# A decoder block's self-attention rewritten: one row-tiled matmul unit for the row maxima of four heads, and the sums of a step in one stretch

**Trace summary.** How to read it: one execution, slowest core, us unless ns; L and a number is a source line. 1 busy time by engine, 2 the same in 40 slices (tenths; PEclk the granted TensorE clock), 3 DMA queues, 4 the chain that set the end, 5 groups by cost and what they waited for, 6 DMA issues and landing times. The chain is left out here.

```text
span 3734.9 us, 60135 instructions
## 1 busy us (share of the span) xinstructions
PE 3288.0 (88%) x19584; PEld 1773.7 (47%) x19584; DVE 2166.2 (58%) x3505; ACT 1079.4 (29%) x2526; POOL 1064.7 (29%) x796
## 2 busy tenths in 40 slices
PE   7996999999999999999999767999999877666668
PEld 6884433333333333333333356777777633332345
DVE  4334978879797887979788644445445420000028
ACT  2221343433434343343434302222222201000113
POOL 0002635334363533536354202222222100000013
PEclk9996999999999999999999978999999998888879
DMA  3546011120111112011111251121121359999944
GB/s 136 191 153 196 24 35 47 32 58 15 48 44 37 47 32 58 15 47 44 36 49 30 75 219 47 57 70 57 56 65 61 101 219 378 409 408 408 408 169 160
DMA packets 208507, 442.76 MB, mean 119 GB/s; under 512 B 17736, under 2 KB 55842, under 8 KB 191634
## 3 DMA queue, kind: packets, MB, share of 16 engines
q1 hardware_dynamic: 198946, 428.46, 33.5%
q10 hardware_dynamic: 9328, 11.32, 0.9%
HBM read 350.23 MB, written 88.93 MB: 118 GB/s over the span
## 5 line engine op out<-in xcount | busy, mean ns | idle before, releaser
L666 ACT ACTIVATE B_e<-B_pS 128x512 f32<-128x512 f32 (+3 forms) x1288 | 654.3, 533 | 1111.1 <-PE B_pS L722 558.4
L578 DVE TENSOR_REDUCE B_mx<-B_pM 128x1 f32<-128x512 f32 (+3 forms) x1342 | 758.9, 601 | 216.2 <-PE B_pM L699 112.7
L631 DVE TENSOR_TENSOR B_em<-B_e,B_mask 128x512 f32<-128x512 f32 (+5 forms) x642 | 638.1, 1003 | 92.6 <-PE B_pD L741 73.7
L555 POOL TENSOR_TENSOR B_em<-B_e,B_mask 128x512 f32<-128x512 f32 (+1 forms) x321 | 423.3, 1321 | 816.5 <-PE B_pD L741 638.8
L696 PE MATMUL B_pM<-B_ks,B_qs 96*128 96x512 f32 (+3 forms) x1342 | 514.7, 447 | 46.6 <-DMA B_ks<-k_lo 25.0
L696 PEld LDWEIGHTS B_pM<-B_ks,B_qs 96*128 96x128 f32 x1342 | 238.4, 197 | 575.9 <-DVE B_mx L578 489.8
L719 PE MATMUL B_pS<-B_qs,B_ks 128*128 128x512 f32 (+3 forms) x1288 | 485.8, 413 | 22.2 <-issue 21.2
L741 PE MATMUL B_pN<-B_em,B_v 128*32 128x512 f32 (+3 forms) x2560 | 307.0, 552 | 33.1 <-DVE B_em L631 14.2
L719 PEld LDWEIGHTS B_pS<-B_qs,B_ks 128*128 128x128 f32 x1288 | 245.6, 196 | 181.8 <-ACT B_e L666 137.8
L741 PE MATMUL B_pD<-B_em,B_ones 128*32 128x512 f32 (+3 forms) x2560 | 303.0, 545 | 0.0
L741 PE MATMUL B_pD<-B_e,B_tiny 128*32 128x512 f32 (+3 forms) x2560 | 300.0, 541 | 0.0
(11 more groups left out here) (266 smaller groups left out, 4974.5 us busy)
## 6 DMA issues: line engine op xcount, KB each, us to landing
ring<-in_L_ffn_e_W_dram SPq DMA_DIRECT2D x128, 1024.0 KB, 17.0
ring<-in_L_ffn_e_Wg_dram SPq DMA_DIRECT2D x64, 1024.0 KB, 21.1
B_qs<-q_hi SPq DMA_DIRECT2D x72, 256.0 KB, 4.5
B_ks<-k_hi SPq DMA_DIRECT2D x72, 256.0 KB, 3.9
A_xin<-in_x_dram SPq DMA_DIRECT2D x10, 1024.0 KB, 13.3
B_qs<-q_lo SPq DMA_DIRECT2D x36, 256.0 KB, 4.5
B_ks<-k_lo SPq DMA_DIRECT2D x36, 256.0 KB, 4.7
B_v<-v_sc SPq DMA_DIRECT2D x36, 256.0 KB, 3.2
```

What stands on the lines that cost most here:

```text
L555: nc.gpsimd.tensor_tensor(em[:, f % SLOTS_EM, HPG - 1, w0:], e[:, f % SLOTS_E, HPG - 1, w0:], mask[:, HPG - 1, u0:u0 + BLK - w0], ALU.mult ...
L578: nc.vector.tensor_reduce(mx[:, h, qt, c:c + 1], pM[:, unit % MBANKS, 0:w], AX.X, ALU.max).then_inc(max_taken, 1)
L631: nc.vector.tensor_tensor(em[:, f % SLOTS_EM, hs, w0:], e[:, f % SLOTS_E, hs, w0:], mask[:, hs, u0:u0 + BLK - w0], ALU.mult).then_inc(mask ...
L666: nc.scalar.activation(e[:, f % SLOTS_E, h, w0:], pS[:, h % SBANKS, w0:], ACT.Exp, scale=SCALE).then_inc(exp_ready, 1)
```

**Timings so far.**

| what | us |
|---|---|
| median of three runs | 3739.71 |
| span of the profiled execution | 3734.9 |
| PE busy (88% of the span) | 3288.0 |
| DVE busy (58%) | 2166.2 |
| ACT busy (29%) | 1079.4 |
| POOL busy (29%) | 1064.7 |
| first and last start of the output division `B_ao` of the self-attention | 416.5 and 2135.6 |

**Task.**

```python
# B = 2, T = 2048, D = 512, H = 16 heads of DH = 32, R = 256
z = T * sigmoid(x.mean(axis=1) @ span_w + span_b)          # one span for each head
dist = clip(idx[:, None] - idx[None, :], 0.0, None)
scores = einsum('bhtd,bhsd->bhts', q, k) / sqrt(DH)
scores = where(causal, scores, NEG_INF)
attn = softmax(scores, axis=-1)                             # needs each row's maximum
mask = clip((R + z[:, :, None, None] - dist) / R, 0.0, 1.0)
attn = attn * mask
attn = attn / (attn.sum(axis=-1, keepdims=True) + 1e-08)
out = einsum('bhts,bhsd->bhtd', attn, v)
```

**Change tried.** The self-attention is written anew.

- Row maxima. Four heads' matmuls form one unit: each contracts the 32 rows of one head, the high parts of queries and keys alone, in a row tile of its own, and writes a bank of its own of the four banks of `pM`. The high parts lie in two new tiles `qh` and `kh`, loaded separately. VectorE reduces all four banks in one instruction. There are 40 units in a round, one in each step, 21 steps ahead of their use, and a unit waits until the one before it has been reduced. The maximum goes into the scores as one row in place of two.
- Sums. The three sums of a step follow each other without score matmuls between them, the plain denominator first; it waits for the exponentials alone.
- Mask product. VectorE takes two heads and GpSimd two. VectorE's mask is cut off at 1 in the product itself; VectorE makes the mask of the next round within the loop, and GpSimd makes masks before the loop only.
- Reciprocal. The 512 columns are inverted in two instructions of 256, in two steps. The numerator and the denominator are copied out at different places.

```diff
-    MROWS = 2 * HPG * NT
-    FILLS = (BPB - 1) * HPG
     ITS = B * HG
+    ROWS = HPG * NT
...
+FLAT = [(qb, kb) for qb in range(BPB) for kb in range(NT * (qb + 1))]
+ENDS = [NT * (qb + 1) * (qb + 2) // 2 - 1 for qb in range(BPB)]
+UNITS = [(qb, qt, c) for qb in range(BPB) for c in [qb] + list(range(qb)) for qt in range(NT)]
+EARLY = 21
+
+
+def unit_of(f):
+
+    return (f - EARLY, 1) if f >= EARLY else (f + STEPS - EARLY, 0)
...
+        qh = sb("B_qh", [P, BPB, BLK], F32R)
+        kh = sb("B_kh", [P, BPB, BLK], F32R)
...
         @block.gpsimd
...
+            pool.wait_ge(span_ready, 1)
+            for c in range(1, BPB):
+                t = slice(c * BLK, (c + 1) * BLK)
+                for h in range(HPG):
+                    then(pool.tensor_scalar(mask[:, h, t], ndist[:, t], 1.0, span[:, h:h + 1], ALU.mult, ALU.add))
+                    then(pool.tensor_scalar(mask[:, h, t], mask[:, h, t], 1.0, 0.0, ALU.min, ALU.max))
+                pool.sem_inc(mask_ready[c], 1)
+
+            def weigh(it, f):
+                w0, u0 = width(f), offset(f)
+                qb, kb = FLAT[f % STEPS]
+                if kb == 0:
+                    pool.wait_ge(mask_ready[qb], it + f // STEPS + 1)
+                pool.wait_ge(exp_ready, it * HPG * STEPS + HPG * (f + 1) + SBANKS)
+                pool.wait_ge(mixed, it * STEPS + STEPS + f + 1 - SLOTS_EM)
+                nc.gpsimd.tensor_tensor(em[:, f % SLOTS_EM, DVE_HEADS:, w0:], e[:, f % SLOTS_E, DVE_HEADS:, w0:],
+                                        mask[:, DVE_HEADS:, u0:u0 + BLK - w0], ALU.mult).then_inc(masked_last, 1)
+
+            def divide(it, qb):
+                n = it * BPB + qb
+                pool.wait_ge(inverse, n * 2 + 2)
+                pool.wait_ge(num_out, n + 2)
+                pool.wait_ge(stored, 16 * n)
+                nc.gpsimd.tensor_tensor(ao[:, :], sums[:, 0, :], sums[:, 1, :], ALU.mult).then_inc(out_ready, 1)
+
+            for f in range(2):
+                weigh(0, f)
             with pool.Fori(0, ITS) as it:
-                program(it, body)
+                for f in range(2, STEPS + 2):
+                    weigh(it, f)
+                    if f - 5 in ENDS:
+                        divide(it, block_end(f - 5))
+                divide(it, BPB - 1)

         @block.vector
...
-                        dve.wait_ge(max_ready, it * UNITS + unit + 1)
-                        nc.vector.tensor_reduce(mx[:, h, qt, c:c + 1], pM[:, unit % MBANKS, 0:w], AX.X, ALU.max).then_inc(max_taken, 1)
-                        unit += 1
...
-                        nc.vector.reciprocal(sums[:, 1, :], sums[:, 1, :]).then_inc(inverse, 1)
...
-                        hs = slice(2 * pair, min(2 * pair + 2, HPG - 1))
-                        dve.wait_ge(exp_ready, it * HPG * STEPS + HPG * f + hs.stop + SBANKS)
-                        if kb == 0 and qb > 0 and pair == 0:
-                            dve.wait_ge(mask_ready, it * FILLS + qb * HPG)
-                        if pair == 0:
-                            dve.wait_ge(mixed, it * STEPS + STEPS + f + 1 - SLOTS_EM)
-                        nc.vector.tensor_tensor(em[:, f % SLOTS_EM, hs, w0:], e[:, f % SLOTS_E, hs, w0:],
-                                                mask[:, hs, u0:u0 + BLK - w0], ALU.mult).then_inc(masked, 1)
...
+            def ramp(it, c, heads, final):
+
+                t = slice(c * BLK, (c + 1) * BLK)
+                for h in heads:
+                    last = nc.vector.tensor_scalar(mask[:, h, t], ndist[:, t], span[:, h:h + 1], 0.0, ALU.add, ALU.max)
+                cut = [h for h in heads if h >= DVE_HEADS]
+                if cut:
+                    ramps[0] += 1
+                    last.then_inc(ramp_step, 1)
+                    dve.wait_ge(ramp_step, it * RAMPS + ramps[0])
+                    carry(dve, dve_carried)
+                    last = nc.vector.tensor_scalar_min(mask[:, cut[0]:cut[-1] + 1, t], mask[:, cut[0]:cut[-1] + 1, t], 1.0)
+                if final:
+                    last.then_inc(mask_ready[c], 1)
...
+            def weigh(it, f):
+                w0, u0 = width(f), offset(f)
+                qb, kb = FLAT[f % STEPS]
+                if kb == 0:
+                    dve.wait_ge(mask_ready[qb], it + f // STEPS + 1)
+                dve.wait_ge(exp_ready, it * HPG * STEPS + HPG * f + DVE_HEADS + SBANKS)
+                dve.wait_ge(mixed, it * STEPS + STEPS + f + 1 - SLOTS_EM)
+                nc.vector.scalar_tensor_tensor(em[:, f % SLOTS_EM, 0:DVE_HEADS, w0:], mask[:, 0:DVE_HEADS, u0:u0 + BLK - w0], 1.0,
+                                               e[:, f % SLOTS_E, 0:DVE_HEADS, w0:], ALU.min, ALU.mult).then_inc(masked, 1)
+
+            def reduce_unit(it, n):
+                qb, qt, c = UNITS[n]
+                w = BLK if c < qb else (qt + 1) * P
+                dve.wait_ge(max_ready, it * STEPS + n + 1)
+                nc.vector.tensor_reduce(mx[:, :, qt, c], pM[:, :, 0:w], AX.X, ALU.max).then_inc(max_taken, 1)
+                if n in ENDS:
+                    dve.wait_ge(max_taken, it * STEPS + n + 1)
+                    nc.vector.tensor_reduce(mm[:, :].rearrange("p (h q) -> p h q", h=HPG), mx[:, :, :, 0:qb + 1],
+                                            AX.X, ALU.max, negate=True).then_inc(neg_ready, 1)
+
+            def take_turned(r):
+                dve.wait_ge(turned, r + 1)
+                at_least(dve, mrow_loaded, 16 * r)
+                nc.vector.tensor_copy(mrow[:, :], pM[0:ROWS, 0, 0:P]).then_inc(mrow_ready, 1)
+
+            def invert(it, qb, half):
+                dve.wait_ge(den_out, it * BPB + qb + 2)
+                at = slice(half * BLK // 2, (half + 1) * BLK // 2)
+                nc.vector.reciprocal(sums[:, 1, at], sums[:, 1, at]).then_inc(inverse, 1)
...
+            plan = {28 + NT * (BPB - 1 - c) + h + 1: (c, h) for c in range(BPB - 1, 0, -1) for h in range(HPG)}
+            plan[STEPS + 1] = plan.pop(STEPS)
             with dve.Fori(0, ITS) as it:
-                program(it, body, U0, R0)
+                for f in range(2, STEPS + 2):
+                    if f == 28:
+                        take_spans(it, (it + 1) % ITS * HPG, it + 2)
+                    if f == STEPS:
+                        dve.wait_ge(masked_last, it * STEPS + STEPS)
+                        carry(dve, dve_carried)
+                        ramp(it, 0, range(HPG), True)
+                    n, later = unit_of(f)
+                    if n == 0 or n - 1 in ENDS:
+                        take_turned(rows_before(it + later, n))
+                    weigh(it, f)
+                    if f - 3 in ENDS:
+                        invert(it, block_end(f - 3), 0)
+                    if f - 4 in ENDS:
+                        invert(it, block_end(f - 4), 1)
+                    reduce_unit(it + later, n)
+                    if f in plan:
+                        c, h = plan[f]
+                        if h == 0:
+                            dve.wait_ge(masked_last, it * STEPS + ENDS[BPB - 2] + NT * (BPB - c) + 1)
+                            carry(dve, dve_carried)
+                        ramp(it, c, [h], h == HPG - 1)
+                invert(it, BPB - 1, 0)
+                invert(it, BPB - 1, 1)

         @block.scalar
...
+            def take(it, qb, half):
+                n = it * BPB + qb
+                act.wait_ge(mixed, it * STEPS + STEPS + ENDS[qb] + 1)
+                if half:
+                    act.wait_ge(out_ready, n + 1)
+                    nc.scalar.activation(sums[:, 1, :], pD[:, :], ACT.Copy).then_inc(den_out, 1)
+                else:
+                    nc.scalar.activation(sums[:, 0, :], pN[:, :], ACT.Copy).then_inc(num_out, 1)

         @block.tensor
...
-                        _, qb, qt, h, c = s
-                        w = BLK if c < qb else (qt + 1) * P
-                        if (qt, h, c) == (0, 0, 0):
-
-                            n = 1 if isinstance(it, int) else it + 1 + next_group[qb]
-                            pe.wait_ge(chunk_loaded[qb], LOADS * n)
-                        pe.wait_ge(max_taken, it * UNITS + unit + 1)
-                        last = nc.tensor.matmul(pM[:, unit % MBANKS, 0:w], qs[0:3 * DH, qb, h, qt * P:(qt + 1) * P], ks[0:3 * DH, c, h, 0:w],
-                                                start=True, stop=(c < qb))
-                        if c == qb:
-                            last = nc.tensor.matmul(pM[:, unit % MBANKS, w - P:w], identb[:, :], later_k[:, :], start=False, stop=True)
-                        last.then_inc(max_ready, 1)
-                        unit += 1
...
+            def turn(r):
+                pe.wait_ge(neg_ready, r + 1)
+                nc.tensor.transpose(pM[0:ROWS, 0, 0:P], mm[:, :].bitcast(F32), ident[:, :]).then_inc(turned, 1)
+
+            def unit(it, n):
+                qb, qt, c = UNITS[n]
+                w = BLK if c < qb else (qt + 1) * P
+                if qt == 0 and c == qb:
```

(168 more changed lines are left out.)

245 lines of the change are left out of this document (61 added, 184 removed).

**Predicted.** TensorE was taken to bound the self-attention stage; 0.9 to 1.0 us less PE time a step, partly lost to waiting, gave about 0.85 us over 320 steps, 270 us off. Predicted 3470 us, range 3385 to 3580.

**Effect.** Run time went down by 5.9%.

The kernel after takes 3523.02 us (median of four runs, 3521.11 to 3523.37) against 3742.18 us before (four runs, among them the three given above): the ratio is 0.9414, 95% interval 0.94 to 0.9427, or 219 us fewer. The forecast was 3470 us with a range of 3385 to 3580.

The account below looks back on a forecast made before the run.

Parts of the forecast that it names:

- TensorE bounds the stage: In the self-attention stage, TensorE was said to be the limit: busy 1410.82 of 1500 us, against VectorE's 1219.67.
- it gains 0.85 us a step: Self-attention step: 0.9 to 1.0 us less PE time, not all arriving because of a 0.2 us wait; about 0.85 us.
- Its terms for the maxima: Maximum matmuls in a step: 1.1 to 1.2 us goes, one unit of four row tiles adds 0.3 to 0.5.
- those for the sums: Three sums a step: back to back 0.2 to 0.3 us less, against a 0.2 us wait for an exponential.
- the row tiles run side by side: Maximum unit: four row tiles run at once like the sums' column tiles, adding 0.3 to 0.5 us, causal bias included.
- the sums gain 0.2 to 0.3 us: Sums back to back: estimated 0.9 us each in place of 1.00, so 0.2 to 0.3 us less for three.
- VectorE fits under the step: VectorE's work a step: reduction 1.9, mask product 1.2, ramps and reciprocals 0.6, so 3.7 us, under the 4.6 us allowed.
- about 0.85 us a step, 320 steps: 270 us: Whole change: the saving in the self-attention loop, 0.85 us in each of 320 steps, comes to 270 us.
- The rival way to a slower kernel: Self-attention loop: row tiles run serially, reduction and mask products chain with TensorE, over 5.5 us a step, about 3780 us; slower 0.04.

**Why the prediction was right, and where it lost 50 us.**

**The cause.** The forecast was 3470 us and the kernel took 3523.02, where it had taken 3742.18. It is 219 us faster because TensorE, which bounds the self-attention, is busy for 0.84 us less in each of 320 steps (5.21 to 4.37 us), and all of it arrives (5.44 to 4.60 us a step): the stage between the first and last output division fell from 1719.1 to 1453.5 us. Against these 265.6 us stand 43.0 us that the head of the stage lost, and 8.9 us behind it. With the score matmuls put back between the sums and all else of the change kept, the stage takes 1574.9 us. So the row-tiled unit of maxima, together with the new split of the mask product and the split reciprocals, brings 144.2 us of the 265.6, and the three sums in one stretch bring 121.4. These two were not tested alone.

**That TensorE bounds the stage: right. That it gains 0.85 us a step: right as a total, and in part by luck.** 0.84 were measured. TensorE sets the pace: with four full-height matmuls issued ahead of the row tiles and VectorE's work left as it is, the kernel took 3760.07 us in place of 3523.02, 206.3 us of it between the first and last division, and a full step 5.39 us in place of 4.81. But the forecast's own terms, 0.9 to 1.0 us of work less 0.2 of waiting, give 0.7 to 0.8 us a step, 224 to 256 us in all, and not the 0.85 that it went on with. Its terms for the maxima come to 0.6 to 0.9 us net and those for the sums to 0.1 at most; with the sums apart the rest of the change brought 0.46 us a step (144.2 / 316), and the stretch of sums 0.38 on top. The one term was too large, the other too small, and the errors cancel.

**That the row tiles run side by side and cost 0.3 to 0.5 us a unit, bias included: right without the bias.** Four row tiles of 32 rows take 0.43 us at full width; a unit with bias took 0.65 us (1231.14 to 1231.79 us with the full-height matmuls ahead of it). Four full-height matmuls took 1.02 us. The Trainium skill ("TensorE: Matmul & The Clock Gate", Part 3, Measured speedup vs the span model) has 3.07 for four row tiles of 32 rows and 512 columns. The factor here, 1.02 / 0.43 = 2.4, is lower; each time runs to the start of the follower, a change of kind included. With that change charged to the row tiles the saving is about 0.4 us in a full step, an estimate; that the four maxima stand together, and no longer among sums and scores at 0.32 us each, is the other part.

**That the sums gain 0.2 to 0.3 us and lose 0.2 to a wait for exponentials: the gain of the sums was right, the net was wrong.** The three sums fell from 3.00 to 2.71 us. The wait is 0.24 to 0.33 us in a full step, but the steps with causal bias, 16 of 40, hardly wait. And a term was missing: a score that stands alone between sums costs 0.1 us more than one of a pair (0.43 and 0.33), twice in a step. With the sums taken apart again and all else kept the kernel took 3642.98 us, 120 us more, or 0.38 us a step. By the Trainium skill ("TensorEngine Tiling (Array Packing)", Key Properties) changing the tiling mode drains TensorE. The trace agrees: in the kernel after a sum takes 0.86 to 0.88 us to a follower of its own kind and 0.97 to a score.

**The stretch of sums needs the rest of the change.** This the forecast did not see; it added the parts up.

| | maxima as before | row-tiled units |
|---|---|---|
| sums apart | 1 | 0.9731 |
| sums together | 0.9995 | 0.9414 |

(Ratios to the kernel before. The right column has the change's other parts too: the mask product split two and two, and the split reciprocals.) In the kernel before, the stretch of sums alone took TensorE's busy time from 1339.69 to 1272.32 us in a window of 1400, and all of it came back as idle time. Up to six maximum matmuls and two scores then stand in the short time outside the stretch. TensorE waits for banks (37.6 us, 16.1 before) and for exponentials (31.9 us, no such row before). That one short unit a step leaves little to crowd, and so lets the gain arrive, is argued from these waits and not shown: no run has the units without the other parts.

**That VectorE fits under the step with 3.7 us: right.** It was busy for 966.39 of 1200 us in the loop, 3.70 a step.

**The step that failed: "about 0.85 us a step, 320 steps: 270 us" was taken for the whole change.** It left out what stands ahead of the loop, where the first division now comes 43.0 us later. Two causes were shown. VectorE's first mask, four instructions of 15.02 us, stood ahead of the first reduction and ended with GpSimd's fills; moved behind the reductions it took 1.67 us, and the kernel 3510.57 us. The units then ran in turn with their reductions, 3.20 us each at full width, with 0.91 of it VectorE's wait for TensorE at a granted clock of 0.50 in that stretch, where four separately used banks had kept VectorE busy. Made in halves they took 2.26 us, and the kernel 3500.16. Together that is 23 us of the time, and the first division comes 20.8 of the 43.0 us earlier. The rest was not isolated. 7.03 us without work for VectorE came to light under it: TensorE's wait for the first row of maxima and the four scores behind it. And 84 head blocks (21 units of four) are reduced ahead of the loop where before there were 62; at 2.26 / 4 us each the 22 more are about 12 us, an estimate.

The 8.9 us behind the last division do not go with the rewrite, and their cause is open. That code is the same everywhere; it takes 1599.3 us in the kernel before, 1605.9 with the old self-attention and its sums put together, 1608.2 in the kernel after and 1599.8 in the kernel after with the full-height matmuls added.

**The rival way to a slower kernel did not come.** It had the row tiles run one after another and everything form one chain of over 5.5 us a step. The row tiles run side by side, a step takes 4.60 us, and inside a round TensorE hardly waits for a reduction. From 700 to 1900 us the trace has six waits at the ends of rounds, 20.4 us in all, and 13 waits for the last reduction of a block's maxima, 13.8 us.

**What to carry to other kernels.**

Price a matmul by the start of its follower and by what that follower is: pairs and stretches of one kind are cheaper than the same matmuls mixed, but only if nothing else has to crowd into the rest of the step. When a loop is rewritten, cost the code ahead of it too: a unit that uses every PSUM bank at once did no harm here where other work stood between two of them, and forced TensorE and VectorE into strict turns where none did. Keep bulk fills on GpSimd away from the moment when VectorE's copies and tensor_scalar instructions are on the path.

**What was unexpected in the hardware.**

- GpSimd fills hold some of VectorE's instructions and not others. In the kernel before, twelve reductions from PSUM ran through such fills one behind the other in 6.96 us, while a cast of 16 columns took 3.55 us and ended with the fill; elsewhere that cast takes 0.17. In the kernel after, four tensor_scalar instructions took 15.02 us in place of 1.67. The Trainium skill ("SBUF — State Buffer", Who interferes with whom) has it so: copy, cast and tensor_scalar can take the port pair shared with GpSimd and then fully block, a reduction on trn2 never does. The traces agree.
- At the end of a round TensorE stops for 3.40 and 3.42 us in a row, and its granted clock is 0.50 from 1720 to 1725 us, that is 1.2 of 2.4 GHz; the first sum behind it takes 1.71 us from start to start in place of 0.88:

```profile
1718.77 0.51 PE L716 MATMUL B_pM<-B_kh,B_qh 32*128 32x512 f32 x4 [3.40 <-DVE B_mx L592]
...
1722.70 0.58 PE L734 MATMUL B_pS<-B_qs,B_ks 128*128 128x256 f32 x1 [3.42 <-issue]
```
